# RWKV decoder layer: first chunk's time shares applied to the inputs instead of to the projection weights

**Profiler page.** How to read it: one execution, slowest core, us unless ns; L and a number is a source line. 1 busy time by engine, 2 the same in 40 slices (tenths; PEclk the granted TensorE clock), 3 DMA queues, 4 the chain that set the end, 5 groups by cost and what they waited for, 6 DMA issues and landing times.

```text
span 170.7 us, 5741 instructions; the slowest of 8 cores (169.4 to 170.7 us)
## 1 busy us (share of the span) xinstructions
PE 155.0 (91%) x2269; PEld 121.7 (71%) x2269; DVE 125.0 (73%) x532; ACT 81.8 (48%) x294; POOL 54.7 (32%) x136
## 2 busy tenths in 40 slices
PE   0498967999999998999999999999999999999883
PEld 0397736678689987887999799668985676556442
DVE  4637865789897588999996899696765457654493
ACT  3406902577266777654533854322462433147241
POOL 4152520622434649754173743230203100000300
PEclk9999999999999999999999999999999999999999
DMA  4999970000000000000000000000000000000000
GB/s 52 276 311 335 342 255 4 2 4 0 6 0 4 2 4 4 0 4 2 4 0 6 4 0 4 31 4 0 6 0 4 6 4 31 0 6 17 14 4 31
DMA packets 3339, 7.59 MB, mean 44 GB/s; under 512 B 496, under 2 KB 1648, under 8 KB 2928
## 3 DMA queue, kind: packets, MB, share of 16 engines
q1 hardware_dynamic: 3312, 7.22, 13.8%
HBM read 6.69 MB, written 0.52 MB: 42 GB/s over the span
## 4 chain that ended last, share of the span: by engine, by line
PE 69%; DVE 17%; ACT 5%; issue 4%; DMA 3%; SPq 0%; POOL 0%; DVEq 0%; ACTq 0%
PE ps_rec L1121 18%; PE ps_rec L1142 14%; PE ps_a L1184 9%; PE ps_rec L1147 8%; PE ps_x L1160 4%; PE ps_rec L1234 4%; DMA wk<-in_wk 3%; PE ps_gu L1276 2%; PE ps_f L1166 2%; DVE gs_hi L759 2%; PE ps_f L1184 2%; PE ps_x L1316 2%; DVE gs_lo L763 1%; PE ps_x L1166 1%; DVE rec L938 1%
## 5 line engine op out<-in xcount | busy, mean ns | idle before, releaser
L1121 PE MATMUL ps_rec<-warm 128*128 128x512 f16 (+2 forms) x237 | 65.0, 346 | 0.0
L569 ACT ACTIVATE ps_ring<-ps_rec 128x8 f32<-128x8 f32 x127 | 20.6, 162 | 61.1 <-PE ps_rec L1147 57.6
L1142 PEld LDWEIGHTS ps_rec<-gs_hi,a_hi 128*128 128x128 f16 x508 | 31.7, 96 | 19.7 <-DVE gs_hi L759 16.1
L1142 PE MATMUL ps_rec<-gs_hi,a_hi 128*128 128x4 f16 x508 | 42.8, 169 | 1.6 <-DVE gs_hi L759 1.3
L1142 PE MATMUL ps_rec<-gs_hi,a_lo 128*128 128x4 f16 x508 | 41.4, 167 | 0.0
L759 DVE SCALAR_TENSOR_TENSOR gs_hi<-tau,ps_ring 128x8 f16<-128x8 f32 x127 | 21.2, 167 | 21.9 <-ACT ps_ring L569 20.6
L1142 PEld LDWEIGHTS ps_rec<-gs_hi,a_lo 128*128 128x128 f16 x508 | 32.8, 97 | 0.1
L1147 PE MATMUL ps_rec<-gs_lo,a_hi 128*128 128x4 f16 x508 | 32.7, 169 | 0.0
L763 DVE TENSOR_TENSOR_SCAN gs_lo<-ps_ring,gs_hi 128x24 f16<-128x24 f32 x127 | 26.2, 207 | 4.3
L1121 PEld LDWEIGHTS ps_rec<-warm 128*128 128x128 f16 x237 | 20.3, 96 | 7.6
L1147 PEld LDWEIGHTS ps_rec<-gs_lo,a_hi 128*128 128x128 f16 x508 | 21.2, 97 | 0.0
(11 more groups left out here) (189 smaller groups left out, 273.8 us busy)
## 6 DMA issues: line engine op xcount, KB each, us to landing
w_in<-in_gate SPq DMA_DIRECT2D x1, 1024.0 KB, 10.0
w_in<-in_up SPq DMA_DIRECT2D x1, 1024.0 KB, 12.5
w_in<-in_down SPq DMA_DIRECT2D x1, 1024.0 KB, 14.7
xin<-in_x SPq DMA_DIRECT2D x4, 128.0 KB, 9.8
cin<-in_ctx SPq DMA_DIRECT2D x1, 512.0 KB, 6.9
out<-ot SPq DMA_DIRECT2D x4, 128.0 KB, 1.7
wk<-in_wk SPq DMA_DIRECT2D x1, 256.0 KB, 4.4
wv<-in_wv SPq DMA_DIRECT2D x1, 256.0 KB, 5.0
```

The lines of the kernel that those rows point to most:

```text
L569: act.activation(state, halves(ps_rec[s.p], s)[:, :, k * B:(k + 1) * B], ACT.Tanh, scale=1.0 / PRE_SCALE).then_inc(s_state, 1)
L1121: pe.matmul(spare[:, 0:w], warm[:, 0:P], warm[:, 0:w], start=not add, stop=True, skip_group_check=add)
L1142: pe.matmul(out(m), w[:, k2, m * P:(m + 1) * P], gs_hi[q][:, :, k2, 2], start=False, stop=False, skip_group_check=True)
```

**Starting point.**

| what | value |
|---|---|
| time, median of 3 runs | 172.67 us (172.61 to 173.52) |
| profiled execution, its own time | 172.56 us |
| its span, slowest core (2) | 170.7 us (cores 169.4 to 170.7) |
| TensorE busy | 155.0 us, 91% |
| VectorE busy | 125.0 us, 73% |
| ScalarE busy | 81.8 us, 48% |
| GpSimd busy | 54.7 us, 32% |
| chain that ended last | TensorE 69%, VectorE 17%, ScalarE 5%, issue 4%, DMA 3% |
| granted TensorE clock | 0.99 to 1.00 in every stretch |

**Computes.**

```python
xx = jnp.concatenate([jnp.zeros_like(x[:, :1]), x[:, :-1]], axis=1)   # x is the layer norm's output
xk = x * time_mix_k + xx * (1.0 - time_mix_k)
xv = x * time_mix_v + xx * (1.0 - time_mix_v)
xr = x * time_mix_r + xx * (1.0 - time_mix_r)
k, v, r = xk @ W_key, xv @ W_value, xr @ W_receptance       # 256 x 256 each
w = -jnp.exp(time_decay)
wkv = _wkv(w, time_first, k, v)
# step: no = max(o, u + k); y = (exp(o - no) p + exp(u + k - no) v) / (exp(o - no) q + exp(u + k - no))
#       no2 = max(w + o, k); p = exp(w + o - no2) p + exp(k - no2) v; q likewise, with 1 for v
x = x + (jax.nn.sigmoid(r) * wkv) @ W_output
# then: a gated tanh recurrence over the 128 time steps (x + xattn(layernorm(x), ctx)),
# and a feed-forward of width 1024 with ternary weights and 8-bit activations
```

**Change tried.** For the first chunk, ScalarE copies each half of the transposed input out of its bank, and then writes three versions scaled by the shares of key, value and receptance (`x_now`). VectorE adds the shifted input times one minus the share (`x_mix`). TensorE multiplies these by the weights as they were loaded (`first_kvr`). The weights `w_now` and `w_before`, used from the second chunk on, are made later and partly on GpSimd. The decay is added in front of the first chunk's exponential instead of inside it (`decay_difference`), the product of exponential and value (`weighted`) goes to VectorE for that chunk, the second chunk's first normalisation and `retention_decay` go to GpSimd, and the second chunk's input is loaded ahead of the receptance weights. Four semaphores per layer norm become one counter; code for that is left out.

```diff
         unmix = sb("unmix", [P, 3, H])
+        x_now, x_mix = (sb(n, [P, 3, H, FIRST.n]) for n in ("x_now", "x_mix"))
         a32, an, ab = (sb(n, [P, H, D]) for n in ("a32", "an", "ab"))
...
         def kvr_bank(s, i):
-            return (ps_a, ps_f, ps_gu[0])[i] if s.c == 0 else ps_a
+            return (ps_x, ps_gu[0], ps_gu[1])[i] if s.c == 0 else ps_a
+        def first_xnT(h):
+            return (ps_a, ps_f)[h][:, 0:FIRST.n]
         def triples(first, n):
...
             eng.tensor_tensor(hb(dif[m][s.set][:]), a, b, ALU.subtract).then_inc(s_dif[m], 1)
+        def weighted(eng, s):
+            wait(eng, s_exp, 3 * s.c + 2)
+            wait(eng, s_kvr[1], s.c + 1)
+            eng.tensor_tensor(hb(bvseg[s.set][:, :, :, 1:s.seg]), hb(bseg[s.set][:, :, :, 1:s.seg]),
+                              hb(vseg[s.set][:, :, :, 1:s.seg]), ALU.mult).then_inc(s_bv, 1)
         def numerator(eng, s):
...
             weight("wv", wv, wv_d)
+            load_x(CHUNKS[1])
             weight("wr", wr, wr_d)
-            load_x(CHUNKS[1])
             sp.dma_start(cin[:], ctx_d).then_inc(ld_ctx, 16)
...
                 last.then_inc(done, 1)
+            def retention_decay():
+                pool.wait_ge(ld_small, 16)
+                pool.wait_ge(s_retdec, len(ret_dec))
+                for n in ret_dec:
+                    for h in range(H):
+                        last = pool.tensor_scalar(ret_dec[n][:, h, :, 1:], ret_dec[n][:, h, :, 1:], cols[:, 7, h:h + 1],
+                                                  0.0, ALU.add, ALU.add)
+                last.then_inc(s_retdec, 1)
+            def mix_weights_before(i):
+                pool.wait_ge(s_unmix, 1)
+                pool.wait_ge(ld_w[("wk", "wv")[i]], 16)
+                for h in range(H):
+                    last = pool.tensor_scalar(w_before[i][:, h], (wk, wv)[i][:, h], unmix[:, i, h:h + 1], 0.0, ALU.mult,
+                                              ALU.add)
+                last.then_inc(s_w_before[i], 1)
             def carry(s, t_from, t_to, ready, done):
...
                                  hb(t_from[s.set][:, :, :, s.steps:s.seg])).then_inc(done, 1)
-            def weigh(s):
-                wait(pool, s_exp, 3 * s.c + 2)
-                wait(pool, s_kvr[1], s.c + 1)
-                pool.tensor_tensor(hb(bvseg[s.set][:, :, :, 1:s.seg]), hb(bseg[s.set][:, :, :, 1:s.seg]),
-                                   hb(vseg[s.set][:, :, :, 1:s.seg]), ALU.mult).then_inc(s_bv, 1)
             def gate_y(s):
...
             run(None, start=[
-                (rstd, FIRST, 0), (mix_weights_r, True), (mix_weights_r, False), (rstd, SECOND, 0),
-                (weigh, FIRST), (numerator, pool, FIRST), (gate_y, FIRST),
+                (rstd, FIRST, 0), (retention_decay,), (mix_weights_before, 0), (rstd, SECOND, 0), (norm1, pool, SECOND),
+                (numerator, pool, FIRST), (gate_y, FIRST),
                 (carry, FIRST, oseg, kseg, s_o, carried_o), (carry, FIRST, qseg, bseg, s_q, carried_q),
...
                 (carry, FIRST, rseg, cseg, s_retr, carried_r),
+                (mix_weights_before, 1), (mix_weights_r, True), (mix_weights_r, False),
             ], pre=[
                 (-49, rstd, 0), (-30, on_pool(difference), 0), (-29, on_pool(difference), 1),
-                (-28, on_pool(difference), 2), (-25, weigh), (-25, denominator), (-21, on_pool(numerator)),
+                (-28, on_pool(difference), 2), (-25, on_pool(weighted)), (-25, denominator), (-21, on_pool(numerator)),
                 (-18, on_pool(quotient)), (-13, rstd, 1), (-5, carry, pseg, bvseg, s_p, carried_p), (-4, residual_bias),
...
                     .then_inc(s_csq, 1)
+            def evac_first(h):
+                act.wait_ge(pe_xnT, h + 1)
+                act.activation(xnT[:, h, B:B + FIRST.n], first_xnT(h), ACT.Copy).then_inc(s_xnT, 1)
+                scaled_first(0, h)
+            def scaled_first(i, h):
+                act.activation(x_now[:, i, h], first_xnT(h), ACT.Copy, scale=cols[:, 2 + i, h:h + 1])\
+                    .then_inc(s_x_now, 1)
             def evac_norm(s):
-                wait(act, pe_xnT, s.c + 1)
+                wait(act, pe_xnT, s.c + H)
                 act.activation(xnT[:, :, B + s.first * B:B + s.end * B], halves(ps_a, s), ACT.Copy)\
...
             def exp_decay(s):
-                if s.c == 0:
-                    act.wait_ge(s_wdec, 1)
                 wait(act, s_dif[0], s.c + 1)
+                if s is FIRST:
+                    act.activation(hb(aseg[s.set][:, :, :, 1:s.seg]), hb(dif[0][s.set][:]), ACT.Exp).then_inc(s_exp, 1)
+                    return
                 for h in range(H):
...
             run(step, start=[
-                (mix_weights_now, 0), (evac_norm, FIRST), (mix_weights_now, 1), (evac_k, FIRST),
-                (exp_decay, FIRST), (evac_v, FIRST), (exp_key, FIRST), (exp_bonus, FIRST), (denominator, FIRST),
-                (evac_norm, SECOND), (evac_r, FIRST), (one_more, FIRST), (square_ctx, FIRST),
+                (evac_first, 0), (evac_first, 1), (scaled_first, 1, 0), (scaled_first, 1, 1), (scaled_first, 2, 0),
+                (scaled_first, 2, 1), (mix_weights_now, 0), (evac_k, FIRST), (mix_weights_now, 1),
+                (exp_key, FIRST), (exp_decay, FIRST), (exp_bonus, FIRST), (evac_v, FIRST), (evac_norm, SECOND),
+                (denominator, FIRST), (evac_r, FIRST), (one_more, FIRST), (square_ctx, FIRST),
             ] + [(weight_sum, *mj) for mj in SUM_START] + [
...
                 last.then_inc(s_seg, 1)
-            def retention_decay():
-                dve.wait_ge(s_retdec, len(ret_dec))
-                for n in ret_dec:
-                    for h in range(H):
-                        last = dve.tensor_scalar(ret_dec[n][:, h, :, 1:], ret_dec[n][:, h, :, 1:], cols[:, 7, h:h + 1],
-                                                 None, ALU.add)
-                last.then_inc(s_seg, 1)
             def retention(s):
...
                 if s.c == 0:
-                    dve.wait_ge(s_seg, 3)
+                    dve.wait_ge(s_retdec, len(ret_dec) + 1)
                 dve.tensor_tensor_scan(flat(rseg[s.set]), flat(ret_dec[s.steps]), flat(cseg[s.set]), 0.0,
...
                 dve.tensor_scalar(unmix[:], cols[:, 2:5, :], -1.0, 1.0, ALU.mult, ALU.add).then_inc(s_unmix, 1)
-            def mix_weights_before(i):
+            def mixed_first(i):
                 dve.wait_ge(s_unmix, 1)
-                dve.wait_ge(ld_w[("wk", "wv")[i]], 16)
                 for h in range(H):
-                    last = dve.tensor_scalar(w_before[i][:, h], (wk, wv)[i][:, h], unmix[:, i, h:h + 1], None, ALU.mult)
-                last.then_inc(s_w_before[i], 1)
+                    dve.wait_ge(s_xnT, h + 1)
+                    dve.wait_ge(s_x_now, H * i + h + 1)
+                    dve.scalar_tensor_tensor(out=x_mix[:, i, h], in0=xnT[:, h, 0:FIRST.n], scalar=unmix[:, i, h:h + 1],
+                                             in1=x_now[:, i, h], op0=ALU.mult, op1=ALU.add).then_inc(s_x_mix, 1)
             def scan_max(s):
                 if s.c == 0:
-                    dve.wait_ge(s_seg, 3)
+                    dve.wait_ge(s_seg, 2)
                 wait(dve, s_kvr[0], s.c + 1)
...
                                        ALU.add, ALU.max).then_inc(s_o, 1)
+            def decay_difference(s):
+                dve.wait_ge(s_wdec, 1)
+                wait(dve, s_o, s.c + 1)
+                for h in range(H):
+                    last = dve.scalar_tensor_tensor(out=dif[0][s.set][:, h], in0=oseg[s.set][:, h, :, 0:s.steps],
+                                                    scalar=wdec[:, h:h + 1], in1=oseg[s.set][:, h, :, 1:s.seg],
+                                                    op0=ALU.add, op1=ALU.subtract)
+                last.then_inc(s_dif[0], 1)
             def scan_q(s):
...
             run(step, start=[
-                (stats1, FIRST), (unmixed,), (norm1, dve, FIRST), (mix_weights_before, 0), (constants,),
-                (mix_weights_before, 1), (retention_decay,), (stats1, SECOND), (scan_max, FIRST),
-                (difference, dve, FIRST, 0), (difference, dve, FIRST, 1), (difference, dve, FIRST, 2),
-                (norm1, dve, SECOND), (scan_q, FIRST), (bonus_q, FIRST), (scan_p, FIRST), (bonus_p, FIRST),
-                (reciprocal, FIRST, 0), (quotient, dve, FIRST), (retention, FIRST), (residual1, FIRST),
+                (stats1, FIRST), (unmixed,), (norm1, dve, FIRST), (constants,), (mixed_first, 0), (mixed_first, 1),
+                (stats1, SECOND), (mixed_first, 2), (scan_max, FIRST), (difference, dve, FIRST, 1),
+                (decay_difference, FIRST), (difference, dve, FIRST, 2), (scan_q, FIRST), (bonus_q, FIRST),
+                (weighted, dve, FIRST), (scan_p, FIRST), (bonus_p, FIRST), (reciprocal, FIRST, 0),
+                (quotient, dve, FIRST), (retention, FIRST), (residual1, FIRST),
```

(48 more changed lines are left out.)

**Effect.** Faster: a run takes 1.5% less time than it did.

| | before | changed |
|---|---|---|
| time, median | 172.65 us (172.61 to 173.52, 4 runs) | 170.22 us (169.78 to 171.34, 4 runs) |
| ratio | | 0.9852, 95% interval 0.9803 to 0.9902 |
| spans of the cores in the profiled execution | 169.4 to 170.7 us | 167.8 to 168.3 us |

The kernel became 2.4 us faster. Executions in the chip's slower state, in which one die's cores show a lower granted clock, are left out of the times and ratios from here on. The profiled execution of the changed kernel took 171.34 us, the longest of its runs, but its slowest core's span of 168.3 us is like that of the others (168.0 to 168.5 us): the extra microsecond lies outside the cores' spans. One event was followed through both traces on all eight cores: the first matmul of the recurrence (step 0). Differences of start times along the way say where the gain arose.

What follows compares the result with a forecast made beforehand. The recurrence was taken to set the end, behind a serial start. Gains of 2.4 us up to the first scan and 0.5 us behind it sum to 2.9 us, less 0.1 us for collisions: 169.9 us, range 169.0 to 171.3 us.

Steps and rivals of the forecast that it cites:

- A microsecond saved in the start arrives at the end: Serial start before the recurrence: TensorE is full from about 30 us at a fixed pace, so savings ahead arrive whole.
- These first products run at half pace, so each is worth double: First chunk's products on TensorE: a group of four takes 1.19 us at 7.42 us, 0.61 us at 13.86 us.
- TensorE starts near 6.4 us, ScalarE is the limit behind it, and the scan starts near 9.3 us: Start to first scan: ScalarE's operations ahead of the key copy limit; scan at 9.3 instead of 11.69 us, gaining 2.4 us.
- Half a microsecond from the new order behind the scan: First scan to reciprocal: constant out of the exponential, reordering, values weighted on VectorE; 5.6 us becomes about 5.1, 0.5 less.
- TensorE's fillers fit with little to spare: Before output projection: second chunk's key products and eight fillers finish in time for its move from 19.93 to about 17.1 us.
- GpSimd keeps up: Between first scan and reciprocal: GpSimd keeps pace; no size of its own given.
- The slower way out, TensorE staying at its slow pace through the second chunk, 176 us: Second chunk's products and twelve fillers stay slow, projection begins near 20.9 us, later stages slow too: 176 us; slower 0.04.

**Why the prediction was right, and where its steps missed.**

169.9 us was forecast (169.0 to 171.3 us) and 170.22 us measured. The main cause is that the first chunk's key and value reach VectorE after half the matrix products. On the slowest core the recurrence's first matmul (step 0) comes 2.33 us earlier. Of these 1.70 us lie between the first key product and the first scan, and 0.49 us between that scan and the reciprocal, where ScalarE had waited for value. From the first key product to the first scan the kernel before needed 4.26 us as the mean of eight cores, the changed one 2.57 us: 1.69 us of the 1.82 us that the mean core gains. With the halved products issued twice in the changed kernel, and the shorter fillers of the kernel before (matmuls whose result nobody uses), this stretch was 4.19 us again, and the time 171.69 us where the kernel before took 172.38 us. With the products of the shifted input left out of the kernel before, and nothing else of the change but its longer fillers, it was 2.70 us. The time hit closer than the steps deserve. The new order's half microsecond came from a wait that the halved products remove by themselves, and 0.2 us of the gain at the scan came from the cores standing closer together.

- **A microsecond saved in the start arrives at the end: right.** The slowest core's step 0 came 2.33 us earlier, and its whole span 2.4 us.
- **These first products run at half pace, so each is worth double: right.** On the slowest core of the kernel before, groups of four rows started 0.86 us apart up to about 12.7 us and 0.44 us apart from 13.9 us on, though the profile gives a granted clock of 1.00 for both stretches. In the changed kernel the first 8 rows took 1.84 us and the next 8 took 1.71 us, from start to start. The factor of two is that between the two levels of 1.2 and 2.4 GHz; before the slow rows TensorE had only 0.66 us of transposes to do and then stood idle for 1.57 us, and the pace rose near 13 us, after products without a break from 7.42 us on. The Trainium skill, in TensorE: Matmul & The Clock Gate, "Part 1: The HAM clock gate", says that "the default state is throttled, and activity releases the throttle"; the rows' durations agree with it here, the profile's clock row does not show it.
- **TensorE starts near 6.4 us, ScalarE is the limit behind it, and the scan starts near 9.3 us: wrong in its steps.** TensorE started at 7.28 us on the slowest core. Input load, normalisation and transposes let ScalarE begin at 6.09 us, where I had reckoned with 5.6 us, and VectorE's first mixing ended at 7.14 us. ScalarE was through in time and waited 0.50 us for TensorE, whose 8 rows took until 9.34 us: TensorE was the limit, not ScalarE. The scan started at 9.85 us there, a gain of 1.84 us and not 2.4 us: this term of the sum was 0.56 us too large.
- **Half a microsecond from the new order behind the scan: the number came, but the new order was not needed for it.** On the slowest core the stretch from scan to reciprocal fell from 5.60 to 5.11 us, as the mean of the cores only from 5.28 to 5.09 us. With the old order put back behind input mixing it was 5.01 us on every core, and with only the shifted input's products left out of the kernel before 5.05 to 5.16 us. The long stretch before had come from the value products: ScalarE's copy of the value stood ahead of the key exponential and waited for them until 14.06 us on that core. Four of the eight cores had this wait and took 5.34 to 5.60 us; the other four took 5.07 to 5.08 us in the kernel before already. Halving the products removed the wait. So does the new order, which puts the copy behind the exponentials: with the products issued twice the stretch was 4.88 us. Either one is enough, so the 0.49 us cannot be split between them; with the products halved, the new order adds at most 0.13 us more, and the changed kernel loses that to the overlap with GpSimd.
- **TensorE's fillers fit with little to spare: right, and this is what the new order buys.** In the changed kernel TensorE stood idle for 0.31 us ahead of the projection. With the old order put back, and so the second chunk's copy behind the denominator, the eight fillers held the output projection until 18.06 us as the mean of the cores (17.27 us in the changed kernel) and cost 0.70 us at step 0. With four fillers the loss was gone (step 0 at 28.07 us against 28.09 us, time 170.39 us). The new order is worth its 0.7 us only together with the longer fillers that came with it.
- **GpSimd keeps up: right, but not free.** On six cores its normalisation of the second chunk began 0.15 us ahead of the scan, and the scan took 0.94 to 0.96 us there instead of 0.71 us. Held until the scan was done, it slowed the operation behind the scan instead: scan to reciprocal fell from 5.09 to 5.02 us only.
- **Not seen at all: the cores' spread.** Before, each core began its products when its key weights had landed and been multiplied, between 6.27 and 7.42 us. Now the weights have to be there only when the mixed input is, and the cores begin between 6.72 and 7.28 us. The mean start did not move (6.93 and 6.99 us), but the slowest core's distance behind the mean at step 0 shrank from 0.82 to 0.31 us, which is 0.5 us of the metric. About 0.2 us of it is there at the first product already (0.49 and 0.29 us) and goes with the weights' load; the other 0.3 us come between scan and reciprocal, where the wait for the value had held up only some cores. The other executions say the same: the slowest core's span was 0.53 to 1.03 us above the cores' mean in seven of the kernel before, and 0.19 to 0.49 us in five of the changed one. As the mean of the cores the scan came only 1.63 us earlier, against 2.4 us in the forecast. That the slowest core's came 1.84 us earlier, and the time within 0.3 us of the forecast, is in part luck.
- **The slower way out, TensorE staying at its slow pace through the second chunk, 176 us: did not happen.** From 13.53 us on its groups of four rows took 0.68 and then 0.61 us.

What stays open is what the longer fillers are for. A kernel that only halves the products and keeps the weights' multiply and the shorter fillers took 172.06 us, where its profiled execution took 170.92 us. In seven of nine executions its slowest cores show a granted clock of 0.978 to 0.990; without these cores it would be near 171.1 us, by an estimate from the spans of the others. No run compares shorter and longer fillers on one chip with the products halved, so the cause of the lower clock is not shown.

**What to carry to other kernels.**

Ahead of a serial chain, scale the small side of a product once instead of both weight copies: the product count halves, which counted at 1.7 us here because these products ran at half pace, and the weights' load gets slack, which took about 0.2 us off the slowest core's distance behind the mean. When work ahead of an engine's queue shrinks, look at what stands in that queue next: here fillers that fitted the new order cost 0.7 us with the old one. Compare all cores and not only the slowest; the two slowest cores' traces show 0.49 us gained behind the scan where the mean core gained 0.19 us, because only half of the cores had the wait.

**What the runs showed of the hardware that I had not expected.**

Operations of VectorE with two inputs can get longer while GpSimd works beside them, and so can GpSimd's. Which of the two pays hung on tenths of a microsecond (GpSimd's times in the profile are rough). The scan of 128x264 took 0.71 us alone. On six cores of the changed kernel GpSimd's normalisation began 0.15 us ahead of it: the scan took 0.94 to 0.96 us, and the normalisation 1.23 us, as it did with VectorE idle. On core 0 it began 0.06 us ahead of the scan: there the normalisation took 1.73 us and the scan 0.71 us. On core 5 it began 0.47 us into the scan, which took 0.71 us; the difference behind it took 0.60 us instead of 0.42 us. Held back behind the scan, the normalisation took 1.57 us, and the pair of differences beside it 0.76 us instead of 0.60 us. The product `fq` (128x256) took 0.70 us beside GpSimd's product of the same size in the kernel before, and 0.43 us in the changed kernel, where that product runs on VectorE. The Trainium skill, in the GPSIMD Engine Reference, "8. Key points", says that GpSimd shares its SBUF interfaces with VectorE and contends with instructions that have two SBUF inputs. The VectorE rows named here that got longer all have two. Not every one with two did: a difference beside the held-back normalisation kept its 0.41 us. Moving the operation in time moved the cost to its new neighbour and won 0.07 us.

The granted clock of 1.00 in the profile stood beside rows that ran at half of the later pace, in both kernels (groups of four started 0.86 us apart, later 0.44 us). For TensorE's pace in the first 13 us the durations of like rows are the measure. The pace did not rise at one time on all cores: in the kernel before, two cores that began their products at 7.40 and 7.42 us reached the faster pace near 10.9 and near 13 us.
